# Last graph: a compared mask tile per head, an earlier product of all, and a shared end

## What was changed

In the last graph alone, the eighth tile of each head is made by VectorE with one compare and multiply out of PSUM, as the first three tiles of the second layer are in every graph; ScalarE leaves it out. The products of all for the eighth tile of nodes are issued in the seventh head instead of the eighth, and their copy in the eighth head instead of after it. At the end VectorE divides and adds for the first four tiles of nodes and GpSimd for the other four, and each half is stored by its own transfer.

```diff
+        neg_last = sb("neg_last", [P, HEADS])
...
+        def ramped(b):
+            return T if b + 1 < B else T - 1
...
-            store_out(B - 1)
-            sp.wait_ge(stored, ZERO_ROWS + B * 16)
+            for half, ready, count in ((slice(0, HALF), last_half_ready, 2), (slice(HALF, T), x4_ready, B)):
+                sp.wait_ge(ready, count)
+                sp.sem_inc(requests_begun, 1)
+                sp.dma_start(out_d[B - 1][:, half, :], xres[:, half, :]).then_inc(stored, 16)
+            sp.wait_ge(stored, ZERO_ROWS + (B + 1) * 16)
...
-                res = xres[:, :, :].rearrange("p t (h f) -> p t h f", h=HEADS)
-                n = all_out[:, :, :, 0:HD]
-                pool.tensor_tensor(n, n, recip[:, :, :].unsqueeze(3).broadcast_to([P, T, HEADS, HD]), ALU.mult)\
+                tiles = slice(0 if b + 1 < B else HALF, T)
+                count = tiles.stop - tiles.start
+                res = xres[:, tiles, :].rearrange("p t (h f) -> p t h f", h=HEADS)
+                n = all_out[:, tiles, :, 0:HD]
+                pool.tensor_tensor(n, n, recip[:, tiles, :].unsqueeze(3).broadcast_to([P, count, HEADS, HD]), ALU.mult)\
                     .then_inc(divided, 1)
...
-                ramps(b, 1, 0, range(3, T))
+                ramps(b, 1, 0, range(3, ramped(b)))
...
-                        ramps(b, 1, head, range(0 if head > 1 else 3, T))
+                        ramps(b, 1, head, range(0 if head > 1 else 3, ramped(b)))
...
-                            values_of_all(head)
+                            if has_next or head < HEADS - 1:
+                                values_of_all(head)
+                            if not has_next and head == HEADS - 2:
+                                values_of_all(HEADS - 1)
...
+                elif ramped(b) < T:
+                    dve.tensor_scalar(neg_last[:, :], ends[:, T - 1, H:2 * H], -1.0, None, ALU.mult)\
+                        .then_inc(v_att, ch.one())
...
-                dve.wait_ge(ramp_ready, b * RAMPS + T - COMPARED + head * T + j + 1)
                 here = pos[:, head % 2, j, :]
-                dve.tensor_tensor(here, here, mask_t[:, j, :], ALU.min).then_inc(pos_ready, 1)
+                dve.wait_ge(ramp_ready, b * RAMPS + T - COMPARED + head * ramped(b) + min(j + 1, ramped(b)))
+                if j >= ramped(b):
+                    if head >= 2:
+                        dve.wait_ge(head_done, b * HEADS + head - 1)
+                    dve.wait_ge(src_spread, b * (1 + HEADS) + head + 2)
+                    dve.scalar_tensor_tensor(out=here, in0=wide_e[head % 2], scalar=neg_last[:, head:head + 1],
+                                             in1=mask_t[:, j, :], op0=ALU.is_gt, op1=ALU.mult)\
+                        .then_inc(pos_ready, 1)
+                else:
+                    dve.tensor_tensor(here, here, mask_t[:, j, :], ALU.min).then_inc(pos_ready, 1)
...
+                if not has_next:
+                    res = xres[:, 0:HALF, :].rearrange("p t (h f) -> p t h f", h=HEADS)
+                    n = all_out[:, 0:HALF, :, 0:HD]
+                    dve.wait_ge(combined_ready, B)
+                    dve.tensor_tensor(n, n, recip[:, 0:HALF, :].unsqueeze(3).broadcast_to([P, HALF, HEADS, HD]),
+                                      ALU.mult).then_inc(last_half_ready, 1)
+                    dve.wait_ge(last_half_ready, 1)
+                    dve.tensor_tensor(res, n, res, ALU.add).then_inc(last_half_ready, 1)
...
+                        if not has_next and head == HEADS - 1 and j == SUM_AFTER + 1:
+                            keep_all(b, 2)
...
-                keep_all(b, 2)
+                if has_next:
+                    keep_all(b, 2)
                 sum_head(b, HEADS - 1)
```

More of the change, by code:

```diff
@@ L283, in graph_layers_kernel @@
         x4_ready = sem("x4_ready")
+        last_half_ready = sem("last_half_ready")
         combined_ready = sem("combined_ready")
```

## The program it belongs to

```python
Wh = (h @ W).reshape(b, n, H, HD).transpose(0, 2, 1, 3)
e1 = jnp.einsum('bhnd,d->bhn', Wh, a1)
e2 = jnp.einsum('bhnd,d->bhn', Wh, a2)
e = e1[:, :, :, None] + e2[:, :, None, :]
e = jnp.where(adj_mask[:, None, :, :] == 0, -jnp.inf, e)
e = jnp.where(e >= 0, e, ALPHA * e)
attn = jax.nn.softmax(e, axis=-1)
h_prime = jnp.einsum('bhij,bhjd->bhid', attn, Wh)
```

## The kernel as it stood

| what | value |
|---|---|
| time, median of 3 runs | 1802.78 us (1801.9 to 1803.38) |
| profiled execution | 1802.9 us, its span 1801.0 us |
| busy over the span | PE 1371.1, DVE 1369.8, ACT 1191.1, POOL 1016.5 us |
| 1752.5 to 1760.4 us, about one head of the last graph | PE 6.90, DVE 6.27, ACT 7.90 us, granted clock 1.00 |
| 1777.6 to 1787.4 us, its last head | PE 8.06, DVE 5.33, ACT 5.04 us, granted clock 0.65 |
| 1787.4 to 1801.0 us, its end | DVE 5.44, POOL 4.09 us, PE and ACT nothing |
| GpSimd's first pass of the end (L429) | 1.93 us mean, 8 times |

### Its profile

How to read it: one execution, slowest core, us unless ns; L and a number is a source line. 1 busy time by engine, 2 the same in 40 slices (tenths; PEclk the granted TensorE clock), 3 DMA queues, 4 the chain that set the end, 5 groups by cost and what they waited for, 6 DMA issues and landing times.

```text
span 1801.0 us, 34718 instructions
## 1 busy us (share of the span) xinstructions
PE 1371.1 (76%) x13403; PEld 1020.8 (57%) x13403; DVE 1369.8 (76%) x4083; ACT 1191.1 (66%) x1609; POOL 1016.5 (56%) x962
## 2 busy tenths in 40 slices
PE   1001488798979898798969888788879897889975
PEld 0000366477556666576547666566657665667654
DVE  5622388898879887898879887988879875983486
ACT  2200357795669847885779846985779656984595
POOL 2777757676576657567575557566676657300000
PEclk9999699898999899898999899898989899989988
DMA  4625232613261134213251235214251124000000
GB/s 161 167 51 52 51 96 57 109 38 92 48 124 35 41 96 86 72 39 97 50 121 37 43 92 105 55 33 107 46 108 33 45 49 52 22 13 1 1 1 12
DMA packets 73885, 114.31 MB, mean 63 GB/s; under 512 B 16723, under 2 KB 50646, under 8 KB 73686
## 3 DMA queue, kind: packets, MB, share of 16 engines
q0 software_dynamic: 29696, 60.88, 19.9%
q1 hardware_dynamic: 43990, 50.95, 8.7%
HBM read 103.37 MB, written 8.39 MB: 62 GB/s over the span
## 4 chain that ended last, share of the span: by engine, by line
PE 39%; DVE 29%; ACT 19%; issue 7%; POOL 5%; DMA 0%; SPq 0%; POOLq 0%; ACTq 0%; DVEq 0%; another core or an unknown queue 0%
ACT pos L610 6%; PE ps_a L1021 5%; DVE pos L1344 5%; PE ps_m L982 5%; PE ps_e L955 4%; POOL gathered L435 4%; PE ps_e L857 4%; ACT vp_sb L596 4%; DVE best_in L1128 3%; PE ps_a L911 3%; DVE gathered L1231 3%; PE ps_m L1009 3%; PE ps_a L974 3%; ACT h L537 3%; DVE v_sb L1422 2%
## 5 line engine op out<-in xcount | busy, mean ns | idle before, releaser
L435 POOL DMA_INDIRECT gathered<-feature_table,idx x832 | 889.1, 1069 | 448.2 <-issue 253.7
L610 ACT ACTIVATE pos<-ps_e,big_dst 128x1024 bf16<-128x1024 f32 x552 | 565.0, 1209 | 25.8 <-DVE pos L1352 13.2
L1344 DVE TENSOR_TENSOR pos<-pos,mask_t 128x1024 bf16<-128x1024 bf16 x512 | 325.6, 687 | 10.0 <-ACT pos L610 9.8
L1021 PEld LDWEIGHTS ps_a<-vp_sb,pos 128*128 128x128 bf16 x4096 | 210.8, 103 | 32.0 <-DVE pos L1344 18.4
L1021 PE MATMUL ps_a<-vp_sb,pos 128*128 128x102 bf16 x4096 | 225.8, 218 | 0.0
L429 POOL TENSOR_TENSOR all_out<-all_out,recip 128x1024 f32<-128x1024 f32 x8 | 15.4, 1928 | 302.0 <-DVE recip L1441 302.0
L1231 DVE TENSOR_TENSOR gathered<-gathered 128x128 f32<-128x128 f32 (+2 forms) x256 | 128.6, 523 | 60.1 <-DMA gathered<-feature_table,idx 55.6
L857 PE MATMUL ps_e<-h_t,src_bc 128*128 128x512 f32 x288 | 139.8, 608 | 0.0
L955 PE MATMUL ps_e<-v_sb 128*128 128x512 f32 x256 | 132.1, 598 | 9.6 <-ACT v_sb L667 9.6
L1390 DVE CUSTOM_DVE_ANT_0 pos<-ps_e,pos 128x1024 f32<-128x1024 f32 x64 | 78.1, 1220 | 76.7 <-ACT pos L678 73.6
L982 PE MATMUL ps_m<-pos 128*128 128x128 f32 x1024 | 128.1, 280 | 8.5 <-DVE xres L1405 8.5
(11 more groups left out here) (192 smaller groups left out, 2512.5 us busy)
## 6 DMA issues: line engine op xcount, KB each, us to landing
adj_sb<-in_adj SPq DMA_DIRECT2D x32, 1024.0 KB, 16.9
gathered<-feature_table,idx POOLq DMA_INDIRECT x832
xin<-in_x SPq DMA_DIRECT2D x8, 512.0 KB, 8.7
x<-in_x SPq DMA_DIRECT2D x8, 512.0 KB, 4.1
feature_table<-h SPq DMA_DIRECT2D x8, 512.0 KB, 5.7
out_x<-xres SPq DMA_DIRECT2D x8, 512.0 KB
over_rows<-feature_table,over_idx POOLq DMA_INDIRECT x96, 5.4
w_sb<-in_w SPq DMA_DIRECT2D x1, 128.0 KB
```

The costliest lines, as they stand in the source:

```text
L435: pool.indirect_dma_start(out=out, out_offset=None, in_=tables[parity], in_offset=bass.IndirectOffsetOnAxis(ap=index, axis=0)).then_inc(do ...
L610: act.activation(pos[:, head % 2, j, :], wide_e[head % 2 if g else 1], ACT.Relu, bias=big_dst[:, j, head:head + 1], scale=STEEP).then_inc( ...
L1021: last = pe.matmul(tiles_a[:, t, 0:6 * W], pos[:, head % 2, j, rows(t)], vp[1][:, j, head, :, :].rearrange("p k w -> p (k w)"), start=Fals ...
L1344: dve.tensor_tensor(here, here, mask_t[:, j, :], ALU.min).then_inc(pos_ready, 1)
```

## Timing with the edit

The kernel now needs 0.51% less time.

The changed kernel takes 1794.04 us (median of five, 1791.63 to 1794.40), the kernel before 1802.84 us beside it: ratio 0.9949, 95% interval 0.9934 to 0.9963. The profiled execution took 1794.2 us with a span of 1792.4 us.

The account below looks back on a forecast made before the run. The prediction took ScalarE's unbroken ramps to pace the last graph's heads, and GpSimd's second pass and the store to carry the end: 1802.8 - 7.4 (heads) - 2.6 (end) = 1792.8 us, range 1789.5 to 1796.5 us.

Parts of the forecast that it names:

- ScalarE's ramps: Last graph's fourth layer: 39 unbroken ramps, 1.01 us each, make TensorE wait; one fewer in eight heads saves 8.1 us of ScalarE.
- ScalarE's new head: Heads after the change: ScalarE 7.1 us, TensorE about 6.9 us, VectorE 7 x 0.64 + 0.92 + 1.28 = 6.7 us.
- the engines to jostle: Heads of the last graph: TensorE's head of about 6.9 us hardly fits either, so engines get in each other's way.
- The heads: Heads of the last graph: of the 8.1 us of ScalarE's ramps removed, 7.4 us counted as gain.
- Head 0: First head, where VectorE is nearly full: its extra 0.64 us delays the splits.
- the moved products: Last head: products of all move out, part of TensorE's possible gain of about 3 us of slow clock there.
- the named way to slower: Compares and waits cost VectorE 1.6 us a head more, pacing heads at over 8.3 us; about 1807 us; slower 0.03.
- The end: After the heads: 2.0 us from GpSimd's passes and 0.6 us from the halved last store, 2.6 us saved.
- GpSimd's two passes, halved: At the end: passes of 1.93 and 2.16 us become halves of 2.1 us together, saving 2.0 us.
- VectorE's half: At the end: VectorE's half takes about 1.3 us and its store leaves earlier.
- the halved last store: At the end: the last store, starting 3.6 us before the end, is halved and saves 0.6 us.

## Looking back

### Why the prediction was right in its sum and wrong in two terms

**The main cause is the one ramp in eight that ScalarE no longer makes.** The forecast was that ScalarE's ramps, 1.01 us each, paced the heads of the last graph. They did: with every ramp put back and the rest of the change kept, the stretch from the spreading of the second source, which opens the heads, to the last product took 70.97 us instead of 66.19 us, TensorE's pauses of 0.4 to 1.2 us before heads 3 to 6 (counted from 0) came back, and the kernel took 1798.23 us (ratio 0.9969 to the kernel before, where the whole change has 0.9949; the intervals overlap a little, and the stretch carries the reading). With the compares and the shared end kept and only the products of all put back in the last head, the stretch took 65.31 us and the kernel 1791.79 us; before the change the stretch took 74.32 us.

**The limit moved to TensorE, and no further.** The forecast had put ScalarE's new head at 7.1 us, above TensorE's 6.9 and VectorE's 6.7, and expected the engines to jostle. After the change TensorE is busy for all of the 41.20 us from head 1 to the end of head 6, at the granted clock 1.00, and heads 1 to 5 take 6.87 to 6.91 us each. Making a second tile of each head on VectorE left heads 1 to 4 at that, with no pause of TensorE and ScalarE waiting up to 0.73 us a head once it had caught up; the kernel then took 1795.23 us. With one tile ScalarE never waits in these heads, and no minimum of VectorE waits for it: its seven ramps take 7.04 us, 0.17 us more than TensorE's head, and the lead that it has from head 0 covers that for these few heads.

**The heads were under-counted, 7.4 us against 8.1 measured.** The forecast took a ramp's 1.01 us off each of eight heads, 8.1 us, and gave back 0.7 us for head 0 and for jostling. The step that failed is that each head gains a ramp's time. Head 0 gained 0.54 us, heads 1 to 6 only 4.01 us, and the last head 3.58 us. Before the change TensorE had no pause to lose ahead of heads 1 and 2, and after it TensorE's own 6.87 us is the floor. In head 6 the moved products took the place of the pause that fell from 2.78 to 1.10 us, and the last head was freed of these products and of its slow clock. That the total is so near 8 x 1.01 us is luck in part. It has a reason as well: behind head 0's splits ScalarE ran without a break both before and after, so its last ramp ended 7.65 us sooner after the second source (61.93 us against 69.58 us).

**Head 0 lost less than was set aside for it.** VectorE's longer work was to delay the splitting of the values there by 0.64 us. It does hold ScalarE up, by 0.27 us ahead of the second split, but the ramp that is gone stood ahead of the splits too: TensorE's wait for the split values fell from 1.71 to 1.16 us, and the time up to head 1 from 19.99 to 19.45 us. With a second compare ScalarE waited 1.85 us at that place, and the time up to head 1 was 20.05 us. In heads 1 to 6 nothing jostled: VectorE is busy for 37.63 of the 41.20 us. So the named way to slower, compares that cost VectorE 1.6 us a head more than counted, did not come; a compare took the 1.28 us that it takes in the second layer.

**The last head gained 3.6 us (8.05 to 4.47), but not through the moved products, which were counted as a help.** Moved alone, with all ramps on ScalarE, they do shorten it to 4.64 us: they fill head 6, TensorE's pause before the last head falls from 2.78 to 1.22 us, and the granted clock stays at 1.00 instead of 0.60. The compares without the move also cut that pause to 1.10 us and keep the clock at 1.00, and the last head takes 5.16 us. Once they are there, the move costs 0.88 us in all: it lengthens head 6 from 6.26 to 7.84 us, where VectorE then waits 1.68 us for TensorE's products before its sum, and the last head ends on VectorE's compare, with TensorE waiting 0.66 us for it. The two gains don't add.

**The end was over-counted, 2.6 us against 1.4 measured.** The step that failed was that GpSimd's two passes, halved, would take 2.1 us beside VectorE's half. From the start of the first to the end of the second they took 3.03 us (1785.97 to 1789.00), against 4.16 us whole, and the time from there to the end of the span fell only from 3.67 to 3.40 us, where 0.6 us were counted for the halved last store: 1.13 + 0.27 = 1.40 us. VectorE's half, put at about 1.3 us, took 2.16 us (1785.82 to 1787.98). The two engines took turns: VectorE's second pass ended 0.55 us behind GpSimd's first, and GpSimd's second 1.02 us behind that. With VectorE's share cut to a quarter, GpSimd's same passes fell from 1.46 and 1.50 to 1.06 and 1.17 us. The Trainium skill, SBUF — State Buffer, section "Who interferes with whom", says that a VectorE instruction with both inputs in SBUF and a GpSimd instruction that reads SBUF share a port pair, which the first to come holds for its whole instruction. The trace agrees: in the kernel with VectorE's share cut, its 128 elements took 1.03 us behind GpSimd's first pass and 0.29 us at the start of it. Why the halved store gave so little stays open. The data of the last transfer moved for about 1.1 us instead of 1.9 us, but from its end to the end of the span about 1.3 us passed instead of 0.8 us, and the profile shows nothing that fills them.

**The sum held because the errors cancel in part, which is luck.** The heads gave 0.7 us more than forecast and the end 1.2 us less. The parts give 8.13 + 1.40 = 9.53 us where 10.0 were forecast. The medians differ by 8.8 us (1802.84 to 1794.04). The profiled span shows why a part is missing there: the layer began 0.93 us later than before, and the profiles of the changed kernel and of four variants, with all but the same instructions ahead, put that start anywhere from 1712.70 to 1715.09 us. So 1794.04 us lies in the forecast's 1789.5 to 1796.5 us, 1.2 us above the 1792.8 us that it named.

### What to carry to other kernels

Where one engine paces a loop and two others are nearly as full, taking a little from it is worth at most the room that the next one has: here some 8 us a head came down to TensorE's 6.87 us, and a second step gave nothing. In a longer loop, a lead as ScalarE has it here, with 7.04 us against 6.87 us, would be used up (an estimate from these two numbers; no run shows it). Moving work to free a last stage should be judged again after the other change, since both may remove the same pause: here the compares and the moved products together gave 8.13 us, the compares alone 9.01 us and the move alone 3.35 us. Halving a pass between VectorE and GpSimd didn't halve it here, where both read two operands from SBUF: 4.16 us became 3.03 us.

### What the runs showed of the hardware

That two engines hold each other up shows in the profile as longer instructions and not as waits: VectorE's pass of 512 elements took 0.69 us and, straight after, 1.43 us with GpSimd's first pass under way. TensorE's granted clock fell to 0.60 in the last head of the kernel before, after a pause of 2.78 us. After the pauses of 1.10, 1.10 and 1.22 us ahead of the last head, in the changed kernel, with the products of all put back into the last head and with all ramps put back on ScalarE, it stayed at 1.00. In the last head the 24 products of all took 1.73 us at 1.00 and 2.32 us in the kernel before.
